# Unread matmuls ahead of the first load and ahead of the first key projections of a two-layer decoder

**Trace summary.** One profiled execution on the slowest core, in us unless ns is written; L12 is line 12 of the kernel. 1 busy time (PEld: TensorE's weight loads), 2 busy tenths in 40 slices (PEclk: granted clock), 3 DMA queues, 4 the chain that ended last, 5 costly groups with the idle time before them and its releaser, 6 DMA issues.

```text
span 234.5 us, 4443 instructions; the slowest of 8 cores (231.7 to 234.5 us)
## 1 busy us (share of the span) xinstructions
PE 213.6 (91%) x1801; PEld 162.6 (69%) x1801; DVE 141.3 (60%) x303; ACT 120.2 (51%) x230; POOL 64.5 (28%) x63
## 2 busy tenths in 40 slices
PE   2799999798999999999997889999999999997992
PEld 1443567676777997796664556878888798854992
DVE  1176997598879524457499687484523426654434
ACT  2023447555457413656458596526755554553444
POOL 1645448984500000000000000044427050195000
PEclk9999999999999999999999999999999999999999
DMA  6999982989619001800000000740000000000001
GB/s 168 265 347 321 330 284 74 331 274 323 264 45 291 25 3 53 307 0 1 3 1 4 0 3 0 196 177 0 0 3 0 0 3 0 4 0 0 3 0 45
DMA packets 3620, 24.32 MB, mean 104 GB/s; under 512 B 560, under 2 KB 1040, under 8 KB 2320
## 3 DMA queue, kind: packets, MB, share of 16 engines
q1 hardware_dynamic: 3600, 24.04, 31.8%
HBM read 23.77 MB, written 0.26 MB: 102 GB/s over the span
## 4 chain that ended last, share of the span: by engine, by line
PE 65%; DVE 15%; ACT 13%; DMA 3%; issue 2%; SPq 0%; DVEq 0%
PE ps L824 7%; PE ps L630 5%; PE ps L584 5%; PE ps L953 4%; PE ps L470 4%; PE ps L1040 4%; DMA S<-in_x_k 3%; PE ps L508 3%; PE ps L496 3%; PE ps L838 3%; PE ps L1002 2%; ACT S L1299 2%; PE ps L681 2%; PE ps L593 2%; PE ps L536 2%
## 5 line engine op out<-in xcount | busy, mean ns | idle before, releaser
L1082 ACT ACTIVATE S<-ps 128x512 f32<-128x512 f32 x36 | 21.1, 593 | 35.9 <-PE ps L470 15.1
L417 POOL TENSOR_TENSOR S_r<-S,S_r 128x1024 fp32r<-128x1024 f32 x4 | 9.6, 2395 | 105.5 <-ACT S_r L1377 105.5
L824 PE MATMUL ps<-HL_r,S_r 128*128 128x256 f32 x136 | 18.3, 284 | 0.7 <-ACT HL_r L1264 0.6
L824 PEld LDWEIGHTS ps<-HL_r,S_r 128*128 128x128 f32 x136 | 16.9, 189 | 1.9 <-issue 1.4
L536 PE MATMUL ps<-first,S 128*128 128x256 f32 x64 | 15.6, 387 | 0.9 <-DVE S L1678 0.6
L496 PE MATMUL ps<-S,VT 128*64 128x256 f32 x128 | 15.8, 387 | 0.0
L584 PEld LDWEIGHTS ps<-S 128*64 128x64 f32 x384 | 12.2, 137 | 3.9 <-issue 3.5
L953 PE MATMUL ps<-OT,S 128*128 128x256 f32 x64 | 14.5, 379 | 0.0
L1726 DVE SCALAR_TENSOR_TENSOR OT<-ps,late,OT 128x256 f32<-128x256 f32 (+1 forms) x14 | 6.8, 484 | 12.6 <-ACT OT L1273 12.6
L584 PE MATMUL ps<-S 128*64 128x64 f32 (+1 forms) x384 | 13.9, 225 | 0.1
L536 PEld LDWEIGHTS ps<-first,S 128*128 128x128 f32 x64 | 11.5, 190 | 3.1 <-DVE S L1678 0.8
(11 more groups left out here) (240 smaller groups left out, 491.6 us busy)
## 6 DMA issues: line engine op xcount, KB each, us to landing
S<-in_x_q SPq DMA_DIRECT2D x2, 2048.0 KB, 17.3
S<-in_x SPq DMA_DIRECT2D x1, 3072.0 KB, 14.0
S<-in_l_o SPq DMA_DIRECT2D x1, 3072.0 KB, 23.5
S<-in_x_o SPq DMA_DIRECT2D x2, 1024.0 KB, 15.3
S<-in_l_comp SPq DMA_DIRECT2D x1, 2048.0 KB, 8.9
S<-in_f SPq DMA_DIRECT2D x1, 2048.0 KB, 10.1
S<-in_x_k SPq DMA_DIRECT2D x2, 512.0 KB, 9.4
S<-in_x_v SPq DMA_DIRECT2D x1, 1024.0 KB, 12.8
```

The source lines that it names most:

```text
L417: g.tensor_tensor(x1q_lo[:, :, cut], x1q_w[:, :, cut], x1q_hi[:, :, cut].bitcast(F32), ALU.subtract).then_inc(q1_wlo, 1)
L824: last = mm(ps[:, 2 + 2 * s + j % 2, 0:CN], w[s][:, k, j * P:(j + 1) * P], x[:, k, :], start=n == 0 and k == 0, stop=n == len(gu) - 1 and ...
L1082: act_(dst, bank(b), ACT.Copy).then_inc(step_free[b], 1)
```

**Starting point.**

- time, median of 2 runs: 235.99 us (235.72 to 236.26)
- time of the profiled execution: 236.27 us
- span of its slowest core (core 3): 234.5 us
- spans of the other cores: 231.7 to 233.7 us
- busy share of PE (TensorE's matmuls): 91%
- busy share of VectorE (DVE): 60%
- busy share of ScalarE (ACT): 51%
- busy share of GpSimd (POOL): 28%

**Patch.** A helper `unread(count, n)` issues matmuls that have the tile `ones` as weights and `ones`, repeated, as `n` moving columns. Their results go to bank 7 and nobody reads them. TensorE waits for `const_g` (the tile is set) and issues eight of 128 columns ahead of its wait for `first`, and two of 512 columns behind the last matmul of line 666, ahead of `cross_keys0(0)`. Nothing else is changed.

```diff
+            def unread(count, n):
+
+                for _ in range(count):
+                    mm(bank(7, n), ones[:], ones[:].unsqueeze(1).broadcast_to([P, n // P, P]), start=True, stop=True, skip_group_check=True)
+
+            pe.wait_ge(const_g, 1)
+            unread(8, P)
             pe.wait_ge(d_first, 16)
             for k in range(KD):
                 last = mm(ps[:, 2, 0:CN], a0k_w[:, k, :], XT[:, k, :], start=k == 0, stop=k == 1)
...
             last.then_inc(a0_vmm, 1)
+            unread(2, 512)
```

**Outcome.** Change in run time: -0.42%.

The changed kernel takes 234.55 us (median of 43 runs, 233.82 to 236.52); the kernel before takes 235.66 us, the median of 42 runs that now include the two shown above. The ratio is 0.9958, with a 95% interval of 0.9948 to 0.9969: 0.4% faster, some 1.0 us by the ratio and 1.1 between the medians. The forecast was 234.2 us in a range of 233.2 to 236.0, and a gain of 0.8%. In some executions two or more cores are granted a clock near 0.81 for some 160 us or longer and the time is 250 to 260 us (2 of 101 executions of the kernel before, 6 of 56 of the changed one, all six among the 13 of its second measurement, and nearly all with some of the experiments); they are left out of every ratio, and why they come, and whether the change makes them likelier, was not settled.

What follows compares the result with a forecast made beforehand. TensorE was taken to run line 470 at the low clock level on the slowest core; 3.1 us saved there less 0.8 waiting for `a0_qrot` gave -2.2 us from 236.27, predicted 234.2 us, range 233.2 to 236.0.

Steps and rivals of the forecast that it cites:

- The bound read from the pace: Line 470 at the start: passes 0.85 us apart against 0.43 later, so TensorE starts at the low clock level.
- The eight narrow matmuls: Ahead of line 661: 16 passes of 0.21 us, 3.4 us from 1.0 to 4.4, covered by idle time.
- The rise by 7.1: TensorE's clock rises between 3.6 and 7.1 us, before line 470 on every core.
- The four wide passes and line 470: Wide passes take 1.7 us, line 470 starts at 9.8 to 10.0, its x8 takes 3.4 us instead of 6.7.
- Case A: Rival: one core misses the clock rise before line 470 and keeps the time, 235.7 to 236.2 us; chance 0.19.
- case B: Rival: the clock level falls again in a pause ahead of `x0_k`, line 470 slow, 236 us; chance 0.03.
- Late next: Ahead of line 690: `a0_qrot`, landing at 12.0 to 12.1, and VectorE's chain decide; TensorE gives back 0.8 us.
- Case D: Rival: `a0_qrot` lands earlier, TensorE's end of line 470 at 13.4 decides, 233.2 us; chance 0.06.
- Constant rest: The kernel behind the start of line 690 takes a constant 218.0 to 218.3 us.
- The sum: Latest line 690 moves from 16.51 to 14.3, -2.2 us from 236.27, giving 234.1; predicted 234.2 us.

Runs made afterwards that it cites:

- the split products: Changed kernel with the second product of the query weights moved to GpSimd, beside VectorE's first product and sum; no ratio (251.14 us).

**Why the prediction held, and where it missed.**

- **The bound read from the pace.** Right. The passes of line 470 ran at half pace before and don't after, with the clock column at 1.00 in both the earlier trace rows. In the experiment with the eight alone the column does read 0.50 at such a pace, on a core that had risen once.
- **The eight narrow matmuls.** They run from 0.98 to about 4.6, 3.6 us of starts instead of 3.4. Line 668 starts at 4.56 on most cores, whenever `first` had landed sooner. Covered on the slowest core, as forecast; on cores 1, 4 and 5 they stand in the chain.
- **The rise by 7.1.** Right: all eight cores have their wide passes at the high level, from 6.3 to 7.9 on. Four instead of eight lift none by then.
- **The four wide passes and line 470.** 1.98 us with the tail, line 470 at 8.14 to 9.69, x8 in 3.6. Right. Case A, a core that misses the rise, did not occur in the two profiles of the changed kernel.
- **The pause (case B).** Pauses up to 0.79 us held in them. That the case was given only 0.03 was right for this change and no more than that: without the wide pair it happens on four of eight cores.
- **Late next.** `a0_qrot` and VectorE's chain, as forecast, on four cores; on the other four the copy of the first keys. The former start line 698 at 12.69 to 13.95, the latter at 13.05 to 13.54. Case D had this copy wrong: with an early landing it let the end of line 470 decide, but the copy, the products and the sum end 0.26 to 0.35 us behind it on those four cores, so its 233.2 is some 0.3 us low.
- **Constant rest.** It is constant from the second group of line 470: 216.3 us on the slowest core of three profiles, and 216.1 to 216.7 on every core of the two profiles of either kernel. Counted from line 690 it grew from 218.0 to 218.3, because line 690 overlapped the end of line 470 before, 1.73 to the next group, and follows a wait now, 1.99. The sum had taken line 690. It ends where other work becomes the limit: without the products, core 5 starts line 698 at 12.16 and ends 220.3 us later, held by the output weights.
- **The sum.** For the profiled executions it is met: -2.2 us forecast, 236.27 to 234.04 measured. In part that is luck: line 690 (698 after) came at 13.95 and not 14.3, and what follows it took 218.3 and not 218.0, and the two misses cancel. **The step that failed is the size of the gain as against the median**, 1.8 us forecast from 235.99 and 1.1 measured from 235.66. Two terms of it were mis-sized. The slowest line 690 before, 16.51, was that of one execution; the second profile has 15.48, and 235.22 us. And the latest landing of `a0_qrot`, 12.1, was taken from eight cores of one execution; the second profile after has 12.96, line 698 at 15.18 and 235.29 us. The 2.2 us between the two first profiles are -0.1 between the two second ones; the medians stand between.

**What to carry to other kernels.**

Look for a stretch in which like instructions have two paces, and price it by what waits next and not by the stretch: 3.1 us of TensorE were worth 2.2 in one execution, and 1.1 in the median. Unread matmuls can cost more than they bring: with four narrow ones ahead of the wide pair, or the pair alone, the kernel was 0.5 to 0.6% slower than with none. Where the slowest of eight cores sets the time, take the latest event from several executions, as one profile shows one draw of it.

**What the runs showed of the hardware.**

- Two kernels differ by two unread matmuls. One kept its clock level over pauses of up to 0.79 us ahead of line 470; the other fell to 0.50 on four cores, behind pauses of 1.81 to 2.19 us, and kept it on the four that paused 0.89 to 1.76, three of which had risen sooner.
- Of a GpSimd product and a VectorE product of 128x512 that overlap, the one that began second was late. On core 4 of the split products VectorE began first, at 11.09, and took 0.69 us; GpSimd, from 11.14, took 1.78, against 1.0 on its own. On core 1 GpSimd began first, at 11.12, and took 1.27; VectorE, from 11.20, took 1.74, against 0.7 in the changed kernel (1.41 for two). The Trainium skill ("GPSIMD Engine Reference", section "Specifications") says that GpSimd shares its SBUF interfaces with VectorE, and that VectorE's instructions with two SBUF inputs are among those that contend. The trace agrees: VectorE's product reads two operands from SBUF, and on either core the two took 1.8 us together.
